# Step sizes of a state-space stage by one softplus function of ScalarE

**Profiler page.** One profiled execution on the slowest core, in us unless ns is written; L12 is line 12 of the kernel. 1 busy time (PEld: TensorE's weight loads), 2 busy tenths in 40 slices (PEclk: granted clock), 3 DMA queues, 4 the chain that ended last, 5 costly groups with the idle time before them and its releaser, 6 DMA issues.

```text
span 831.0 us, 16113 instructions; the slowest of 8 cores (823.2 to 831.1 us)
## 1 busy us (share of the span) xinstructions
PE 743.0 (89%) x5728; PEld 527.1 (63%) x5728; DVE 587.3 (71%) x1011; ACT 624.7 (75%) x1184; POOL 440.1 (53%) x274
## 2 busy tenths in 40 slices
PE   6266699996698679999999999999999999999985
PEld 2133466654465247777777777777777777777764
DVE  1699521116675888888888888888888888888442
ACT  4667574545633668988899888998889988899853
POOL 0877101121466687566675668556865576665310
PEclk9689989999599999999999999999999999999996
DMA  7930100003600001001200031002100110000000
GB/s 210 298 107 0 51 0 1 1 0 129 175 1 27 32 2 52 2 1 34 92 13 1 2 84 53 2 1 83 55 1 2 51 29 2 2 2 2 2 1 17
DMA packets 13970, 33.59 MB, mean 40 GB/s; under 512 B 3244, under 2 KB 5836, under 8 KB 12260
## 3 DMA queue, kind: packets, MB, share of 16 engines
q1 hardware_dynamic: 13892, 32.57, 12.9%
HBM read 28.04 MB, written 4.52 MB: 39 GB/s over the span
## 4 chain that ended last, share of the span: by engine, by line
PE 70%; DVE 10%; issue 7%; POOL 6%; ACT 5%; DMA 1%; SPq 1%; DVEq 0%; POOLq 0%; ACTq 0%
PE banks L1297 12%; PE banks L1064 12%; PE banks L1209 7%; PE banks L1275 7%; PE banks L1159 6%; PE banks L1358 5%; PE banks L489 4%; PE banks L475 4%; DVE h L383 3%; PE banks L1260 3%; PE banks L1389 2%; POOL conv_acc L827 1%; PE banks L129 1%; POOL qk_rot L1124 1%; DMA pick<-in_pick 1%
## 5 line engine op out<-in xcount | busy, mean ns | idle before, releaser
L1117 POOL TENSOR_TENSOR qk_rot<-qk_rot,rot_b 128x1024 f32<-128x1024 f32 x60 | 142.2, 2371 | 4.3 <-DVE rot_b L1111 4.3
L1244 POOL TENSOR_TENSOR prob<-prob,row_inv 128x1024 f32<-128x1024 f32 x30 | 57.1, 1904 | 159.6 <-DVE row_inv L1239 159.6
L1124 POOL TENSOR_TENSOR qk_rot<-qk_rot,rnorm 128x1024 f32<-128x1024 f32 x60 | 114.3, 1905 | 27.4 <-ACT rnorm L1088 27.4
L1297 PE MATMUL banks<-y_t,w_vo 128*128 128x128 f32 x960 | 127.8, 277 | 0.6 <-ACT y_t L1030 0.5
L1297 PEld LDWEIGHTS banks<-y_t,w_vo 128*128 128x128 f32 x960 | 118.0, 191 | 15.8 <-issue 13.3
L1064 PE MATMUL banks<-w_qk,x_a 128*128 128x512 f32 x240 | 122.8, 614 | 3.8 <-DVE rot_b L1111 3.6
L1110 DVE TENSOR_TENSOR qk_rot<-banks,rot 128x512 f32<-128x512 f32 x120 | 82.9, 691 | 23.6 <-ACT qk_sq L1070 20.5
L1070 ACT ACTIVATE qk_sq<-banks 128x512 f32<-128x512 f32 x120 | 71.7, 597 | 24.8 <-PE banks L1064 20.5
L1111 DVE TENSOR_TENSOR rot_b<-banks,rot 128x512 f32<-128x512 f32 x120 | 81.7, 681 | 0.0
L1363 ACT ACT_TABLE_LOAD x60 | 77.0, 1283 | 1.0
L1159 PE MATMUL banks<-ident,qk_rot 128*128 128x128 f32 x480 | 73.2, 276 | 2.7 <-issue 1.4
(11 more groups left out here) (188 smaller groups left out, 1436.3 us busy)
## 6 DMA issues: line engine op xcount, KB each, us to landing
w_qk<-in_w_qk SPq DMA_DIRECT2D x6, 1024.0 KB, 6.1
vo_mem<-vo_out SPq DMA_DIRECT2D x8, 512.0 KB, 4.5
w_vo<-vo_mem SPq DMA_DIRECT2D x4, 1024.0 KB, 6.0
wv_t<-in_wv_t SPq DMA_DIRECT2D x12, 256.0 KB, 5.4
w_o<-in_w_o SPq DMA_DIRECT2D x12, 256.0 KB, 6.2
w_up<-in_w_up SPq DMA_DIRECT2D x1, 2048.0 KB
w_dn<-in_w_dn SPq DMA_DIRECT2D x1, 2048.0 KB
w<-in_w SPq DMA_DIRECT2D x6, 341.0 KB, 3.4
```

The costliest lines, as they stand in the source:

```text
L1117: nc.gpsimd.tensor_tensor(both, both, rot_b[:, side * INNER:(side + 1) * INNER], ALU.add).then_inc(S["rope%d" % side], 1)
L1124: nc.gpsimd.tensor_tensor(heads, heads, rnorm[:, u, side * HEADS:(side + 1) * HEADS].unsqueeze(2).broadcast_to([P, HEADS, DH]), ALU.mult). ...
L1297: ins = nc.tensor.matmul(out_bank(u, 6)[:, 0:BLK], w_vo[:, layer % 2, HP * r + hp, :], y_t[:, i, :], start=(i == 0), stop=(i == HEADS - 1))
```

**Starting point.**

| what | value |
|---|---|
| time, median of 3 runs | 836.01 us |
| time of the profiled execution | 833.4 us |
| its span, slowest core | 831.1 us |
| busy share of the span: TensorE, ScalarE, VectorE, GpSimd | 89%, 75%, 71%, 53% |
| first scan of the recurrence starts | 40.82 us |
| scans of two neighbouring rounds start | 56.71 and 59.73 us |
| VectorE busy from 60 to 90 us | 30.00 of 30.00 us |
| granted TensorE clock, 8 to 20, 20 to 35, 35 to 60, 60 to 90 us | 1.00, 0.66, 0.72, 1.00 |

**Reference program.**

```python
x_dbl = einsum('bld,ed->ble', u, W_x)
dt_raw, B_sel, C_sel = x_dbl[..., :64], x_dbl[..., 64:80], x_dbl[..., 80:]
dt = jax.nn.softplus(einsum('blr,dr->bld', dt_raw, W_dt) + b_dt)
A_bar = exp(dt[..., None] * A)                   # A = -exp(A_log), 16 states
dB_u = (dt * u)[..., None] * B_sel[:, :, None, :]
h = associative_scan((A_bar, dB_u), axis=1)
y = einsum('bldn,bln->bld', h, C_sel)
return y + u * D_param
```

**Modification.** The argument of softplus is read from PSUM by one Softplus activation for each chunk, with a table load ahead of both and another behind them. The polynomials are gone from VectorE and GpSimd. dt*u is formed in two equal chunks, one on GpSimd and one on VectorE. The second part of the weight products (`layer_vo` with part 1) and both evictions move into rounds 0 and 1 of the recurrence.

```diff
-    def softplus_dve(dve, ch, at):
-        t, z, q = tmp[:, 0, at], tmp[:, 1, at], tmp[:, 2, at]
-        ch.link(nc.vector.tensor_tensor(t, z, e_abs[:, at], ALU.mult))
-        ch.link(nc.vector.tensor_tensor(z, t, t, ALU.mult))
-        rest_low(dve)
...
-    def softplus_pool(pool, ch, at):
...
@@ tensor
-        for part in range(2):
-            if part == 1:
-                pe.wait_ge(k.L["vo_kept"], 1)
-            layer_vo(nc, k, pe, part, 2)
+        layer_vo(nc, k, pe, 0, 2)
         pe.wait_ge(S["a_lo"], NCH)
         pe.wait_ge(S["a_r1"], NCH)
...
             ins.then_inc(S["a_c_mm"], 1)
+            if n == 0:
+                pe.wait_ge(k.L["vo_kept"], 1)
+                layer_vo(nc, k, pe, 1, 2)
+            if n == 1:
+                pe.wait_ge(k.L["vo_kept"], 2)
             if n >= 1:
                 y_mm(n - 1)
@@ scalar
-        for c in range(NCH):
-            act.wait_ge(S["a_dt_mm"], c + 1)
-            at = slice(c * BANK, (c + 1) * BANK)
-            nc.scalar.activation(e_abs[:, at], bank[c][:, :], ACT.Abs,
-                                 bias=avec[:, N_ST:N_ST + 1]).then_inc(S["a_abs"], 1)
...
-            nc.scalar.activation(e_abs[:, at], e_abs[:, at], ACT.Exp, scale=-1.0).then_inc(S["a_eabs"], 1)
...
-            nc.scalar.activation(tmp[:, 1, at], e_abs[:, at], ACT.Ln, bias=k.eps[:, 1:2]).then_inc(S["a_log"], 1)
...
-            nc.scalar.activation(tmp[:, 1, at], tmp[:, 1, at], ACT.Exp, scale=-1.0).then_inc(S["a_recip"], 1)
-        layer_vo_keep(nc, k, act, 0, 2)
+        act.preload_act_table_set("softplus")
...
         for c in range(NCH):
             at = slice(c * BANK, (c + 1) * BANK)
-            nc.scalar.activation(relu[:, at], bank[c][:, :], ACT.Relu,
-                                 bias=avec[:, N_ST:N_ST + 1]).then_inc(S["a_relu"], 1)
+            act.wait_ge(S["a_dt_mm"], c + 1)
+            nc.scalar.activation(dt[:, at], bank[c][:, :], ACT.Softplus, bias=avec[:, N_ST:N_ST + 1]).then_inc(S["a_dt"], 1)
+        act.preload_act_table_set("natural_log_exp_and_others")
...
-        layer_vo_keep(nc, k, act, 1, 2)
-        act.wait_ge(S["a_dt"], 1)
-        act.wait_ge(S["a_dt_pool"], 1)
+        act.wait_ge(S["a_dt"], NCH)
         act.wait_ge(S["a_ready"], 1)
...
                                      scale=a_neg[:, n:n + 1]).then_inc(S["a_abar"], 1)
+            if n < 2:
+                layer_vo_keep(nc, k, act, n, 2)
@@ vector
-        ch = Chain(dve, S["a_link"], 0)
-        dve.wait_ge(S["a_recip"], NCH)
-        softplus_dve(dve, ch, DVE_PART).then_inc(S["a_dt"], 1)
+        for c in range(NCH):
+            dve.wait_ge(S["a_mid"], c + 1)
+            nc.vector.tensor_tensor(rest[64:96, c, :], rest[64:96, c, :], bc3[64:96, c * BANK:(c + 1) * BANK],
+                                    ALU.subtract).then_inc(S["a_r2"], 1)
+        dve.wait_ge(S["a_dt"], NCH)
+        second = slice(BANK, SLEN)
+        nc.vector.tensor_tensor(dtu[:, second], dt[:, second], u_all[:, second], ALU.mult).then_inc(S["a_dtu"], 1)
@@ gpsimd
-        pool.wait_ge(S["a_recip"], 1)
-        softplus_pool(pool, Chain(pool, S["a_link_pool"], 0), POOL_PART).then_inc(S["a_dt_pool"], 1)
...
+        pool.wait_ge(S["a_dt"], 1)
+        first = slice(0, BANK)
+        nc.gpsimd.tensor_tensor(dtu[:, first], dt[:, first], u_all[:, first], ALU.mult).then_inc(S["a_dtu_pool"], 1)
```

More of the change, by code:

```diff
@@ L175 @@
 DT_RANK = 64
-ATANH = (1.000000003840879, 0.3333316082070072, 0.20012297614909472, 0.13982578878397325, 0.14078889156761287)
 NCH = SLEN // BANK
-POOL_PART, DVE_PART = slice(0, 320), slice(320, SLEN)
 def ssm_weights(k):
@@ L200, in ssm_stage @@
     raw = sb("raw", [DT_RANK, NCH, BANK])
-    e_abs = sb("e_abs", [P, SLEN])
-    relu = sb("relu", [P, SLEN])
-    tmp = sb("tmp", [P, 3, SLEN])
     rest = sb("rest", [96, NCH, BANK])
@@ L208, in ssm_stage @@
     hc = sb("hc", [P, 2, MAIN])
-    S = k.sems("""a_exp a_ready a_raw_mm a_raw a_dt_mm a_abs a_eabs a_log a_relu a_bc_mm a_hi a_r1 a_mid a_r2 a_lo
-        a_link a_link_pool a_recip a_dt a_dt_pool a_dtu a_b_mm a_b a_abar a_dbu a_c_mm a_scan a_hc
+    S = k.sems("""a_exp a_ready a_raw_mm a_raw a_dt_mm a_bc_mm a_hi a_r1 a_mid a_r2 a_lo
+        a_dt a_dtu a_dtu_pool a_b_mm a_b a_abar a_dbu a_c_mm a_scan a_hc
         a_y_mm a_out""")
@@ L214, in ssm_stage @@
     in_banks = lambda first: halves(k.banks[:, first * BANK:(first + 2) * BANK])[:, :, 0:HALF]
-    def rest_low(dve):
-        for c in range(NCH):
-            dve.wait_ge(S["a_mid"], c + 1)
-            nc.vector.tensor_tensor(rest[64:96, c, :], rest[64:96, c, :], bc3[64:96, c * BANK:(c + 1) * BANK],
-                                    ALU.subtract).then_inc(S["a_r2"], 1)
-    def softplus_dve(dve, ch, at):
-        t, z, q = tmp[:, 0, at], tmp[:, 1, at], tmp[:, 2, at]
-        ch.link(nc.vector.tensor_tensor(t, z, e_abs[:, at], ALU.mult))
-        ch.link(nc.vector.tensor_tensor(z, t, t, ALU.mult))
-        rest_low(dve)
[L230 to L236, removed]
-    def softplus_pool(pool, ch, at):
[L239 to L248, removed]
     def tensor(pe):
@@ L313, in scalar @@
                                  ACT.Copy).then_inc(S["a_hi"], 1)
-        for c in range(NCH):
-            act.wait_ge(S["a_dt_mm"], c + 1)
-            at = slice(c * BANK, (c + 1) * BANK)
-            nc.scalar.activation(e_abs[:, at], bank[c][:, :], ACT.Abs,
-                                 bias=avec[:, N_ST:N_ST + 1]).then_inc(S["a_abs"], 1)
-            act.wait_ge(S["a_abs"], c + 1)
-            nc.scalar.activation(e_abs[:, at], e_abs[:, at], ACT.Exp, scale=-1.0).then_inc(S["a_eabs"], 1)
-            act.wait_ge(S["a_eabs"], c + 1)
-            nc.scalar.activation(tmp[:, 1, at], e_abs[:, at], ACT.Ln, bias=k.eps[:, 1:2]).then_inc(S["a_log"], 1)
-            act.wait_ge(S["a_log"], c + 1)
-            nc.scalar.activation(tmp[:, 1, at], tmp[:, 1, at], ACT.Exp, scale=-1.0).then_inc(S["a_recip"], 1)
-        layer_vo_keep(nc, k, act, 0, 2)
+        act.preload_act_table_set("softplus")
         for c in range(NCH):
@@ L404, in gpsimd @@
     def gpsimd(pool):
-        pool.wait_ge(S["a_recip"], 1)
-        softplus_pool(pool, Chain(pool, S["a_link_pool"], 0), POOL_PART).then_inc(S["a_dt_pool"], 1)
[L407 to L410, removed]
+        pool.wait_ge(S["a_dt"], 1)
+        first = slice(0, BANK)
+        nc.gpsimd.tensor_tensor(dtu[:, first], dt[:, first], u_all[:, first], ALU.mult).then_inc(S["a_dtu_pool"], 1)
+        pool.wait_ge(S["a_dtu_pool"], 1)
+        pool.wait_ge(S["a_dtu"], 1)
         for n in range(N_ST):
```

**Effect.** New time over old: 0.9894, so faster.

The changed kernel takes 826.0 us (median of 4 runs) against 835.64 us for the kernel before on the same chip (median of 4): a ratio of 0.9894, 95% interval 0.9853 to 0.9935. It is faster by about 1%, between 5 and 12 us. One of the four runs of each kernel was slow (849.93 and 899.66 us): the medians count it, the ratio and its interval leave it out.

A forecast was written before the change was run, and what follows sets the result against it. The prediction took the first stage's wait for step sizes as the bound, then a recurrence held by VectorE at 3.02 us a round. Terms: 836.0 - 9.3 (earlier copy of B) + 1.0 (moved work) = 827.7 us, range 823 to 833.

The forecast's parts named there:

- Every engine waits for the step sizes: First stage: the last polynomial result releases the copy of B at 36.59 us, and the recurrence follows.
- ScalarE's chain of 7.72 us and the product of 1.03: First stage: loads, copies and softplus passes, then TensorE's spreading product, release the copy of B at 27.3, 9.3 us earlier.
- The charge of 1.0 us for the first rounds: Rounds 0 and 1: two moved evictions of about 1.2 us each and sixteen products delay early scans, costing 1.0 us.
- the stall that the prediction named: Rounds 2 and 3: a stall already there, in which some of the early scans' delay disappears; no separate size given.
- Later stages keep the rest: After the first stage: later stages are serial and keep the remaining gain, 836.0 - 9.3 + 1.0 = 827.7 us.
- The way to a slower kernel: Rounds: moved products keep TensorE's clock low twelve further rounds, giving back 13 us, about 841; slower by over 2%: 0.02.

**Why the prediction was right, and which of its terms was mis-sized.**

The forecast was 827.7 us, faster but within 2%; 826.0 us and a ratio of 0.9894 (0.9853 to 0.9935) were measured. The main cause of the gain: the first copy of B, which opens the recurrence, waited for the step sizes, last for VectorE's polynomial. With softplus in one function it waits for ScalarE's short chain and one product of TensorE. Call "the path" the time from ScalarE's last copy of the high bf16 part of B and C to that first copy of B, and "the output" the start of the stage's last operation. The path is 8.83 us in place of 18.06, to 0.02 on every core, and this gain of 9.2 us is nearly the whole gain of the kernel.

The time follows the path through all the kernels that were run. The path became shorter by 0.0 us with only the evictions moved, 5.0 with the polynomials left out, 7.2 with the change but the evictions in their old place, 9.2 with the change, and 11.8 to 12.2 with the change and no table loads. The ratios to before were 1.001, 0.9939, 0.9914, 0.9894 and 0.9861, which at 835 us are gains of -1, 5, 7, 9 and 12 us, each give or take 2 to 3.

**Every engine waits for the step sizes.** Held. With the polynomials left out of the kernel before, and all of ScalarE's passes kept, this path fell from 18.06 to 13.10 us and the time to 0.9939 of before. With only the two evictions and the second sixteen products moved into the rounds, it stayed at 18.06 and the time at 1.001.

**ScalarE's chain of 7.72 us and the product of 1.03.** The prediction added up two loads, six copies and two softplus passes, and let the product release the copy of B. Measured: 7.62 from the end of the copy at 20.06 to 27.68, and 1.21 to the start of the copy of B, of which the product is 1.03 and the hand-over on both sides of it 0.18, which the sum left out. One softplus pass lasts 0.684 us by its group of instructions, as I estimated, but two back to back overlap and take 1.27 together. That explains the 0.1 that the chain is shorter. The side work did run beside the chain: no idle time stands in it. The Trainium skill, "ScalarE: Activation LUTs", section "What ACT_TABLE_LOAD costs", gives the load 1283 ns and a drain of about 1380 ns more with every switch. The load agrees (1283 ns); the drain doesn't show here: a load begun at 25.24 us takes 1.28, and the next copy starts at 26.54, 0.02 behind its end. With both loads left out the path shrank by 2.57 us on the cores where TensorE's product kept its 1.03, not by 5.3. The measurement decides: 1.3 us each.

**The parts of the 9.23 us.** Three kernels cut them so, one behind the other: the kernel before without the polynomials, the changed kernel with the weight products and evictions in their old place, and the changed kernel. The path loses 4.96 when the polynomials go (18.06 to 13.10), 2.25 when Softplus and two loads stand in place of Abs, Exp, Ln, Exp and Relu (13.10 to 10.85), 2.02 when the weight products and evictions leave the front (10.85 to 8.83). Of the 2.02, 1.08 is the eviction and 0.93 a wait for the weight products, which only the short chain brings about. The order matters: the last step alone, in the kernel before, is worth 0.00. ScalarE then only idles longer, 6.88 in place of 5.03 us, for VectorE.

**The charge of 1.0 us for the first rounds.** The prediction charged 1.0 us for the two evictions and sixteen products that now stand in rounds 0 and 1. This is the term that was mis-sized. From the first scan of round 0 to the first scan of round 15 the cores took 46.13 us in the median before and 46.71 after: 0.58. In the changed kernel with the weight products and evictions put back into their old place it was 46.15, which gives 0.56. On the slowest cores the delay was 0.58 us at round 1, 0.82 at round 2 and 0.61 at round 3, so some of it did disappear in the stall that the prediction named, and the delay begins at ScalarE: its first eviction stands ahead of the exponentials of round 1, and the first scan of that round waits 0.50 us for one of them. The same move in the kernel before cost 0.30 (46.43 against 46.13). A gain of 0.32 was left out: the first product of GpSimd with B no longer stands behind a product of dt and u over 704 columns, which before could start only when VectorE was done. So the net charge was some 0.26. With 9.23 in place of 9.3 and 0.26 in place of 1.0, the sum gives 9.0 us, which is what the stage shows at its output (73.84 to 64.85).

**Later stages keep the rest.** The prediction carried the gain of the stage whole to the end. From the output of the stage to the end the cores took 731.3 to 738.9 us before and 731.7 to 738.8 after. The forecast of 8.3 us and the 9.6 between the two medians both lie inside the interval of the ratio, and so do the 9.0 of the stage. What stays open is whether the 0.6 us between 9.0 and 9.6 come from anything but this spread.

**The way to a slower kernel.** The prediction's strongest rival had TensorE at its lower clock through twelve further rounds, giving back 13 us. It didn't come. The first y product (TensorE's products that add up y) took 2.34 us at 38.41 and the second 1.24 at 41.67, as the second did at 49.07 before the change; the granted clock was 0.97 from 41 to 48 us, against 0.50 in the same stretch before. In both kernels the first rounds run at 1.2 GHz and the rest at 2.4, up to the last rounds, where the clock falls once more on some cores of either kernel (told below).

**What to carry to other kernels.**

Find what ends last in front of the serial part, and measure from a common event to it: engine time off that path (26 us of busy time went away here) is worth only what the path loses, 9 us. Moving work off an engine that idles for another brings nothing until the other is shortened; moving the two evictions into the rounds was worth 0.00 us of the path before and 2.02 us after, and cost 0.30 and 0.56 us in the rounds. One activation function of another table set costs two loads of 1.28 us, in full when ScalarE is the path, and it still beat the chain of functions that it replaced.

**What the runs showed of the hardware.**

**The clock in the last rounds makes the spread of the cores.** In each trace TensorE's clock falls to 0.50 ahead of the rounds and rises again in one of the first ones. The moment differs between cores, but from the first scan of round 0 to that of round 15 the cores of one execution differ by at most 0.5 us (45.77 to 46.14 us before, 46.29 to 46.75 after). The spread of up to 2 us comes behind that scan. TensorE then has no more rows of B to spread and waits 1.50 us for VectorE in a round, in place of 1.06, and on some cores its clock falls again. Where the granted clock stayed at 1.00 the output came 5.4 us behind that scan, on all cores of all runs; where the last y products ran at the lower level it came after 6.0 to 7.0. Two cores of the kernel before, the first at 0.57 and the second at 1.00:

```profile
87.16 1.20 DVE L383 TENSOR_TENSOR_SCAN h<-banks,dbu 128x512 f32<-128x512 f32 x1
...
89.63 4.47 PE L277 MATMUL banks<-hc,ident 128*128 128x320 f32 x8
...
94.14 0.88 DVE L400 SCALAR_TENSOR_TENSOR x_b<-u_norm,avec,banks 128x640 f32<-128x640 f32 x1 [3.03 <-PE banks L277]
```

```profile
86.72 1.21 DVE L383 TENSOR_TENSOR_SCAN h<-banks,dbu 128x512 f32<-128x512 f32 x1
...
90.73 1.34 PE L277 MATMUL banks<-hc,ident 128*128 128x320 f32 x4 [0.52 <-DVE hc L390]
...
92.12 0.88 DVE L400 SCALAR_TENSOR_TENSOR x_b<-u_norm,avec,banks 128x640 f32<-128x640 f32 x1 [1.44 <-PE banks L277]
```

Why the clock falls there on some cores and not on others stays open. It fell on three cores before and on two after the change. So a reading within one stage is safest on its parts ahead of the last rounds.

**A gain at the front that was lost again.** Without the table loads, five cores still had TensorE's higher level when the first spreading product came, and had the first copy of B at 5.82 us rather than 6.26. They did not keep the gain: first scan to output took 52.8 to 53.7 us on them, and 52.1, 52.1 and 52.8 on the three others. The scans of the rounds didn't differ (46.74 to 46.76 us against 46.68 to 46.75); the clock's fall in the last rounds met all five of them and one of the three.

**VectorE beside GpSimd.** Each subtraction of 32x512 took 1.1 us while GpSimd worked on its polynomial (2.14 for two in the kernel before) and 0.68 without it, in the changed kernel and in the kernel before with the polynomials left out. The Trainium skill, "SBUF — State Buffer", section "Terms", says of the port pair that the two engines share that the loser "**fully blocks**". The longer rows agree in direction, but no run here separates the port from other causes, as the polynomial was taken from both engines at once.
